# Graph attention on one core: weighing, y, inverse rows, projection and reciprocal placed elsewhere in the eight-tile loop

### What is the reference?

```python
def gat_layer(x, graph, W, b):
    h = x @ W
    s = jnp.einsum('bnd,bmd->bnm', h, h) * graph
    s = jnp.where(s == 0.0, NEG_INF, s)
    a = jax.nn.softmax(s, axis=2)
    return jnp.einsum('bnm,bmd->bnd', a, h) + b

heads = jax.vmap(lambda W, b: gat_layer(flow_x, graph, W, b))(Wh, bh)   # 8 heads, D = 128
...
x = jax.nn.leaky_relu(cat, negative_slope=0.01)
out = gat_layer(x, graph, W_out, b_out)
```

### What does the change do?

On TensorE, the second half of the first weighing (`weigh(v-1, 0, 2)` and `(0, 3)`) goes ahead of tile 2's scores; it stood behind them. `repeat_inverse` goes to the head of tile 4's step, ahead of scores 6 and the turn of tile 4; `project` to the head of tile 5's, ahead of scores 7 and the turn of tile 5. ScalarE takes z at tile 5 instead of 6, behind Exp 6. On VectorE, `fold_sum` goes ahead of mask 2; the high part of y's first half goes ahead of mask 3, with the low part left behind it; `normalise` goes to the head of tile 4, ahead of mask 6; the first reciprocal goes from tile 6 to tile 5. No work is added or removed.

```diff
@@ ScalarE, unit
-                    if t == 6 and not first:
-                        take_proj(v - 1, prev_out)
                     if t < 7:
                         exp(v, t + 1)
                     elif not last:
                         exp(v + 1, 0)
+                    if t == 5 and not first:
+                        take_proj(v - 1, prev_out)
@@ TensorE, unit
                 for t in range(T):
+                    if t == 0 and not first:
+                        weigh(v - 1, 0, 2, prev_out)
+                        weigh(v - 1, 0, 3, prev_out)
+                    if t == 4 and not first:
+                        if last:
+                            pe.wait_ge(s("z"), v)
+                        else:
+                            pe.wait_ge(s("y_out"), 2 * v + 4)
+                        if back is not None:
+                            pe.wait_ge(s("h_x2"), back + 1)
+                        repeat_inverse(v - 1)
+                    if t == 5 and not first:
+                        project(v - 1, prev_out)
                     if t < 6:
                         scores(v, t + 2, o)
...
-                        for cc, part in (((0, 2), (0, 3)), ((1, 0), (1, 1)), (), ((1, 2), (1, 3)))[t]:
+                        for cc, part in ((), ((1, 0), (1, 1)), (), ((1, 2), (1, 3)))[t]:
                             weigh(v - 1, cc, part, prev_out)
...
-                    if t == 4 and not first:
...
-                        repeat_inverse(v - 1)
-                    if t == 5 and not first:
-                        project(v - 1, prev_out)
@@ VectorE
-            def take_y(v, cc):
+            def take_y_high(v):
+
+                dve.wait_ge(s("y"), 2 * v + 1)
+                if not isinstance(v, int) or v >= 2:
+                    dve.wait_ge(s("scores"), 8 * (v - 1) + 1)
+                nc.vector.nop(nofuse=True)
+                nc.vector.tensor_copy(at(y_hi, v % 2, slice(0, HALF)), ps[:, 7, :]).then_inc(s("y_hi"), 1)
+
+            def take_y_low(v, cc):
 
                 half = slice(cc * HALF, cc * HALF + HALF)
...
                 dve.wait_ge(s("y_hi"), 2 * v + cc + 1)
                 nc.vector.tensor_tensor(at(y_lo, v % 2, half), ps[:, 7, :], at(y_hi, v % 2, half), ALU.subtract).then_inc(s("y_out"), 1)
@@ VectorE, unit
                 for t in range(T):
+                    if t == 4 and not first:
+                        normalise(v - 1)
                     if t == 4 and h_batch is not None:
                         take_h(h_batch, 0)
                         take_h(h_batch, 1)
+                    if t == 0 and not first:
+                        fold_sum(v - 1)
+                    if t == 1 and not last:
+                        take_y_high(v + 1)
                     if t < 6:
                         mask(v, t + 2)
...
-                    if t == 0 and not first:
-                        fold_sum(v - 1)
                     if t == 1 and not last:
-                        take_y(v + 1, 0)
+                        take_y_low(v + 1, 0)
                     if t == 2 and not first:
                         invert(v - 1, 1)
                     if t == 3 and not last:
-                        take_y(v + 1, 1)
+                        take_y_low(v + 1, 1)
                     if t >= BY_DMA:
                         copy(v, t)
-                    if t == 4 and not first:
-                        normalise(v - 1)
-                    if t == 6:
+                    if t == 5:
                         invert(v, 0)
```

More of the change, by code:

```diff
@@ L1401, in normalise @@
                 nc.vector.tensor_tensor(onorm[:], osum[:], ps[:, 7, :], ALU.mult).then_inc(s("normed"), 1)
-            def take_y(v, cc):
-                half = slice(cc * HALF, cc * HALF + HALF)
[L1406 to L1411, removed]
+            def take_y_high(v):
[5 more added lines that the diff above has]
+            def take_y_low(v, cc):
+                half = slice(cc * HALF, cc * HALF + HALF)
                 dve.wait_ge(s("y_hi"), 2 * v + cc + 1)
@@ L1465, in _ @@
             x_parts(1)
-            take_y(0, 0)
+            take_y_high(0)
+            take_y_low(0, 0)
             x_parts(2)
-            take_y(0, 1)
+            take_y_low(0, 1)
             x_parts(3)
```

### Where does the old version spend its time?

One profiled execution on the slowest core, in us unless ns is written; L12 is line 12 of the kernel. 1 busy time (PEld: TensorE's weight loads), 2 busy tenths in 40 slices (PEclk: granted clock), 3 DMA queues, 4 the chain that ended last, 5 costly groups with the idle time before them and its releaser, 6 DMA issues.

```text
span 2128.3 us, 40492 instructions
## 1 busy us (share of the span) xinstructions
PE 1853.9 (87%) x10439; PEld 985.8 (46%) x10446; DVE 1567.0 (74%) x2831; ACT 1499.5 (70%) x2262; POOL 1416.8 (67%) x964
## 2 busy tenths in 40 slices
PE   7787666289999999999999999999999999999994
PEld 5443222144554554554455455455445445554542
DVE  3558997777777776777777677777767767776776
ACT  3214444278877887887788788878878878887883
POOL 0117997247776776877677677767767776776672
PEclk9989998589999999999999999999999999999997
DMA  8000000045544544544454454544544454454453
GB/s 208 30 0 1 0 0 1 10 80 98 99 83 83 111 80 80 108 88 93 88 95 89 83 104 84 102 85 84 99 83 93 92 106 80 87 110 79 82 90 69
DMA packets 635430, 166.97 MB, mean 78 GB/s; under 512 B 631920, under 2 KB 633200, under 8 KB 635376
## 3 DMA queue, kind: packets, MB, share of 16 engines
q1 hardware_dynamic: 629824, 165.10, 40.7%
q10 hardware_dynamic: 5552, 1.20, 0.4%
HBM read 13.13 MB, written 2.10 MB: 7 GB/s over the span
## 4 chain that ended last, share of the span: by engine, by line
PE 64%; DVE 12%; issue 9%; ACT 6%; POOL 4%; SPq 1%; DMA 1%; DVEq 1%; ACTq 0%; POOLq 0%
PE ps L827 18%; PE ps L840 12%; PE ps L857 12%; PE ps L862 6%; ACT probs L454 5%; DVE masked L1369 4%; PE ps L879 4%; PE ps L898 3%; PE ps L639 2%; POOL adjT L1573 2%; DVE y_lo L1413 2%; DVE y_hi L1411 2%; POOL tmp_d L1569 2%; PE ps L869 2%; PE ps L887 1%
## 5 line engine op out<-in xcount | busy, mean ns | idle before, releaser
L1369 DVE CUSTOM_DVE_ANT_0 masked<-ps,adj_mask,cur_scale 128x1024 f32<-128x1024 f32 x576 | 736.2, 1278 | 249.1 <-PE ps L827 200.5
L1618 POOL TENSOR_TENSOR d_lo<-probs,d_hi 128x1024 f16<-128x1024 f32 x288 | 615.2, 2136 | 93.0 <-ACT d_hi L463 93.0
L1610 POOL TENSOR_SCALAR zm<-zc 128x512 f32<-128x512 f32 x142 | 272.4, 1918 | 353.6 <-ACT zc L491 302.8
L454 ACT ACTIVATE probs<-masked,shift 128x1024 f32<-128x1024 f32 x288 | 328.6, 1141 | 44.2 <-DVE inverse L1386 41.3
L827 PE MATMUL ps<-ax,y_hi 128*128 (+1 forms) x1152 | 348.6, 384 | 1.1 <-ACT ax L545 1.1
L827 PE MATMUL ps<-ax,y_lo 128*128 (+1 forms) x1152 | 345.4, 382 | 0.0
L454 ACT ACTIVATE probs<-masked,neg_max 128x1024 f32<-128x1024 f32 x288 | 329.4, 1144 | 1.2 <-DVE neg_max L1369 1.0
L840 PE MATMUL ps<-ident,probs 128*128 128x128 f32 x2304 | 304.4, 275 | 19.3 <-DVE ax L1420 14.9
L463 ACT ACTIVATE d_hi<-probs 128x1024 f16<-128x1024 f32 x288 | 304.0, 1055 | 20.2
L840 PEld LDWEIGHTS ps<-ident,probs 128*128 128x128 f32 x2304 | 264.3, 142 | 96.7 <-issue 36.9
L862 PE MATMUL ps<-pt,xs 128*64 128x256 f32 x2304 | 279.4, 384 | 33.6 <-DVE osum L1394 33.6
(11 more groups left out here) (258 smaller groups left out, 2409.4 us busy)
## 6 DMA issues: line engine op xcount, KB each, us to landing
pt_hi<-d_hi SPq DMA_TRANSPOSE x288, 3.3
pt_lo<-d_lo SPq DMA_TRANSPOSE x288, 3.3
adjT<-in_adjT SPq DMA_DIRECT2D x8, 512.0 KB, 6.6
tmp_d<-in_adj SPq DMA_DIRECT2D x8, 512.0 KB, 4.0
x_nat<-in_x SPq DMA_DIRECT2D x8, 256.0 KB, 7.9
out<-x SPq DMA_DIRECT2D x4, 512.0 KB, 4.5
mask_t<-in_HT SPq DMA_DIRECT2D x2, 256.0 KB, 4.4
w_all<-in_WhT ACTq DMA_DIRECT2D x2, 256.0 KB, 6.4
```

The lines of the kernel that those rows point to most:

```text
L454: act.activation(probs[:, t % 4, :], masked[:, t % 2, :], ACT.Exp, scale=-1.0, bias=(shift if t < BY_DMA else neg_max)[:, t % 2:t % 2 + 1] ...
L1369: nc.vector.tensor_tensor_reduce(out=masked[:, t % 2, :], in0=ps[:, 2 * (t % 2):2 * (t % 2) + 2, :].rearrange("p a b -> p (a b)"), in1=adj ...
L1610: g.tensor_scalar(zm[:], zc[:, cc, :], 0.0, -0.99, ALU.min, ALU.mult).then_inc(s("zm"), 1)
L1618: g.tensor_tensor(d_lo[:, t, :], probs[:, t, :], d_hi[:, t, :], ALU.subtract).then_inc(s("d_lo"), 1)
```

### How long did it take before?

| item | value |
|---|---|
| median of three runs | 2128.02 us |
| profiled execution, its own time | 2130.18 us |
| profiled span | 2128.3 us |
| PE busy | 1853.9 us (87%) |
| DVE busy | 1567.0 us (74%) |
| ACT busy | 1499.5 us (70%) |
| POOL busy | 1416.8 us (67%) |
| PE share of the chain that ended last | 64% |
| DVE share of the same chain | 12% |
| PE clock from slice 11 of 40 to the 39th | 9 of 10 tenths or more |

### Did it help?

The edit cost 2.3% of the run time.

The kernel after took 2177.29 us (median of four runs, 2175.2 to 2177.96), the kernel before 2127.89 us in the same comparison. The ratio is 1.0228, 95% interval 1.0216 to 1.024: 49.4 us slower.

What follows compares the result with a forecast made beforehand. TensorE was taken to bound about 16.6 us of a 21.77 us unit, VectorE and ScalarE the other 5.16. Terms of 0.2, 0.4 and 0.3, together about 0.75 us on some 70 units, about 50 us, gave 2178 us, range 2138 to 2210.

Steps and rivals of the forecast that it cites:

- the inverse rows meet a wait that scores 6 used to hide: Tile 4's head: TensorE arrives after about 3.35 us, y's low part ends after 3.84 us, so it stands some 0.4 us.
- perhaps another 0.3 us: Turn 6: mask 7 and the copy of turned tile 5 no longer fit behind turn 5 and the next scores.
- normalising ahead of mask 6 costs: VectorE before turn 6: normalising before mask 6, with the projection delaying scores 7, makes turn 6 wait perhaps 0.3 us.
- the unit's head: First weighing's end to y's second half: 6.2 - 5.16 - 0.86, about 0.2 us longer per unit.
- the new path: From the weighing's end through fold, mask 2, y high, mask 3 and y low to TensorE: about 6.2 us.
- the old path: From the first weighing's end through low sum, fold, Exp, mask 3, y high and y low to L887: 5.16 us.
- some 70 units: Whole kernel: the number of units given the loss of about 0.75 us each, about 50 us in all.

### Why was the prediction right, and where two of its terms were off?

**The main cause.** The kernel was slower because the change moved two short pieces of TensorE work, the inverse rows and the projection, from behind the turns of tiles 4 and 5 to ahead of the scores of tiles 6 and 7. Two waits came of it, 0.39 us at the inverse rows and 0.55 us at turn 6, in an ordinary unit of 22.75 us that took 21.99 before; the rest of the change gave back 0.12 us. The rest is the first weighing ahead of scores 2, the fold ahead of mask 2, the high part of y ahead of mask 3 and the reciprocal at tile 5. With the rest alone the kernel took 2120.1 us, with the early inverse rows, normalising, projection and z alone 2204.3 us, with both 2177.3 us, with neither 2127.9 us. With the inverse rows exchanged with scores 6, and the projection and normalising late as in the kernel before, it took 2121.0 us; with the inverse rows ahead of scores 6 and all else the same, 2172.8 us.

**What was right: the inverse rows meet a wait that scores 6 used to hide.** The prediction said that TensorE gets to the inverse rows 3.35 us after the start of y's second half, while the low part of that half is ready after 3.84 us, and put the wait at 0.4 us. The step from the second weighing's last half to the inverse rows grew from 1.88 to 2.27 us, 0.39 us. It goes (1.88) as soon as scores 6 stand ahead. Both terms were read a little long: in the kernel after TensorE would be there after 3.28 us (0.44 + 0.96 + 1.88) and starts the inverse rows after 3.67 (1119.30 to 1122.97).

**Right in kind, too small in size: turn 6.** The prediction said that the projection ahead of scores 7 makes mask 7 and copy 5 late for turn 6, "perhaps another 0.3 us". It was 0.55 us: 1.41 us from scores 0 of the next unit to turn 6, where 0.86 is the work. The reason given was also half the story. With the projection behind turn 5 again the wait at turn 6 went, but one of the same size stood at turn 5, and the time stayed at 2173.8 us. What the runs show is a delay of nearly fixed length from scores to a later turn: scores t are masked on VectorE, then turned tile t-2 is copied out there, and turn t-1 waits for that copy. From scores 6 to turn 5 or scores 7 to turn 6 this took 3.15 to 3.17 us where it was the limit, and 3.22 where turn 4 and its copy ended last:

| kernel | stretch | us |
|---|---|---|
| after | scores 7 (1126.35) to turn 6 (1129.52) | 3.17 |
| projection behind turn 5 | scores 6 (1123.09) to turn 5 (1126.24) | 3.15 |
| projection behind turn 5, inverse rows between scores 6 and turn 4 | scores 6 (1101.21) to turn 5 (1104.43) | 3.22 |
| before | scores 6 (1108.01) to turn 5 (1111.18) | 3.17 |

Two scores and one turn fill 2.6 us of it. Before, the inverse rows (0.44) lay in the first stretch and the projection (1.06) in the second, and each was nearly all the filling that its stretch needed, or more. The kernel before, its timeline:

```profile
1108.01 0.61 PE L827 MATMUL ps<-ax,y_hi 128*128 x2
...
1108.88 1.04 PE L840 MATMUL ps<-ident,probs 128*128 128x128 f32 x8
1109.76 0.60 PE L869 MATMUL ps<-ident,rinv 128*128 128x128 f32 x4
1110.19 0.59 PE L827 MATMUL ps<-ax,y_hi 128*128 x2
...
1111.18 1.09 PE L840 MATMUL ps<-ident,probs 128*128 128x128 f32 x8
1112.20 1.13 PE L879 MATMUL ps<-onorm,w 64*128 64x512 f32 x4
...
1114.13 1.04 PE L840 MATMUL ps<-ident,probs 128*128 128x128 f32 x8
```

The change took the inverse rows out of the first stretch and put the projection into it, which left the second (scores 7 to turn 6) empty. The projection behind scores 7 and ahead of turn 5 is inside both, and that kernel, with the wait at the inverse still in it, took 2152.5 us. Five orders of the two pieces thus agree with one account, with one thing beside it: there 0.15 us of the wait at turn 6 stayed, because turn 5, its copy and turn 6 took 1.94 us from turn to turn and only scores (0.87) stood between the turns.

That normalising ahead of mask 6 costs was a rival. With the projection behind turn 5, the kernel took 2172.8 us with the normalising moved back and 2173.8 us without, no difference; beside the early projection itself the normalising was not tried in its old place. ScalarE's z went back together with the projection and has no run of its own.

The Trainium skill, "PSUM — Partial Sum Buffer", section "Engine vs sequencer instructions", states that matmuls start and complete in program order. The trace agrees: while turn 6 waits (0.39 us in brackets at 1129.52) nothing behind it starts, though the next scores do not need that copy.

**What was wrong: the head.** The prediction had the unit's head, from the end of the first weighing to y's second half, 0.2 us longer, because the fold now stands ahead of mask 2. It got 0.12 us shorter, and the new head alone made the kernel faster (2120.1 against 2129.5 us beside it). The forecast of the new path was nearly right, the old path was read too short. From the end of the first weighing (taken as the start of what follows it) to y's second half, the kernel after takes 6.41 us in an ordinary unit (1135.63 to 1142.04). For the kernel before I took one unit, the first behind a batch's change: 5.33 us by this measure (1217.14 to 1222.47). An ordinary unit before takes 5.66 us (1121.06 to 1126.72): y high starts 1.76 us after mask 3 there (1123.31 to 1125.07), not 1.53. With the right base, and less the 0.86 us by which the first weighing now ends earlier, 6.41 - 5.66 - 0.86 = -0.11 us. That unit of the kernel before:

```profile
1121.06 0.38 PE L887 MATMUL ps<-ax,g_hi 128*128 x1
...
1123.31 1.28 DVE L1369 CUSTOM_DVE_ANT_0 masked<-ps,adj_mask,cur_scale 128x1024 f32<-128x1024 f32 x1 [0.52 <-ACT probs L454]
...
1125.07 0.69 DVE L1411 CAST y_hi<-ps 128x512 f32 x1 [0.28 <-issue]
...
1126.72 0.39 PE L887 MATMUL ps<-ax,g_hi 128*128 x1 [0.74 <-DVE y_lo L1413]
```

This is the kernel after, its head's timeline in an ordinary unit:

```profile
1113.78 0.85 DVE L1397 TENSOR_TENSOR osum<-ps,low_sum 64x256 f32<-64x256 f32 x2 [1.65 <-ACT low_sum L478]
...
1114.65 1.28 DVE L1372 CUSTOM_DVE_ANT_0 masked<-ps,adj_mask,cur_scale 128x1024 f32<-128x1024 f32 x1
...
1116.44 0.69 DVE L1412 CAST y_hi<-ps 128x512 f32 x1 [0.30 <-issue]
...
1118.46 0.69 DVE L1418 TENSOR_TENSOR y_lo<-ps,y_hi 128x512 f32 x1
...
1119.30 0.39 PE L887 MATMUL ps<-ax,g_hi 128*128 x1 [1.24 <-DVE y_lo L1418]
```

VectorE stands 1.65 us before the fold, a time in which it used to mask tile 2, whose scores now come later, and TensorE then stands 1.24 us for the low part of y. Before, it stood 0.55 us at the second weighing (for the fold) and 0.74 us at y's second half, 1.29 in all. The two waits became one of nearly the same length, so the 0.86 us of an earlier first weighing came through as 0.12.

**The sum.** Predicted 0.2 + 0.4 + 0.3, rounded down to 0.75 us a unit; measured -0.12 + 0.39 + 0.55, less a few hundredths, 0.76 us. The total (2178 predicted, 2177.3 measured) is closer than its parts deserve: two errors of about 0.3 us cancelled, and that is luck. The factor of some 70 units was also rough. From the first inverse rows to the last the kernel after takes 50.6 us more: 36.7 us in the 47 ordinary units, 8.8 in the output layer's, 2.3 in the last two spacings and 2.9 in the 14 units around a batch's h. The output units lose more, about 1.1 us each. Their inverse rows meet a wait that the prediction did not have: x is transposed into bank 7 just ahead of them, and they wait 1.16 us for ScalarE's read of it (2028.54 to 2030.32 us, from the transposes to the inverse rows), a time that scores 6 and turn 4 used to fill.

**What stays open.** Some stretches run at the lower of TensorE's two clock levels (1.2 and 2.4 GHz): two in the trace before, one after, five with the new head alone, three with the early inverse rows, normalising, projection and z alone (granted clock 0.50 in one of these, from 2029.5 to 2031.5 us). Each costs up to 1.65 us, and what sets one off is not shown. The traced execution of the kernel with the new head alone is therefore some 5 us longer than its order explains, an estimate from three more stretches of 1.65 us. The early reciprocal was in every run that had the new head, so its own share of the 0.12 us is not known.

### What carries over to other kernels?

On an engine that runs its list in order, a short independent piece is filling: before moving one "earlier", find which wait it stands in front of. Measure the round trip of each hand-over in the loop (here scores, mask, copy, turn: 3.2 us; turn, copy, turn: 1.9 us) and count the work that the in-order engine has inside it in the old order and in the new one (2.6 us plus what is put there). Take the base from several units of the steady loop, not from the one next to a batch's change: here one unit's head was 0.33 us off, more than the effect.

### What did the runs show that I had not expected?

A wait can move without changing: with the projection put back behind turn 5, 0.55 us left turn 6 and 0.54 us came up at turn 5, unit 22.75 us both times. And an exchange of two neighbours, the inverse rows of 0.44 us and scores 6 of 0.86 us, with no work added, was worth 51.8 us of 2173: with scores 6 ahead the wait at the inverse rows is gone, and that at turn 5 is down from 0.54 to 0.18 us. The Trainium skill, "Perfetto Trace Analysis", section "Optimization Strategy", says of bubbles that repeat on the engine that should be busy that there may not be enough SBUF or PSUM for the next tile. Here turned tiles have one pair of PSUM banks, and the gap was there or not by order alone, with the same buffers; whether a second pair would remove it wasn't tried.
